# Scattering weighted expert rows to their tokens' places, and summing nine loaded rows in one operation

## The chip, the cores and the metric

One core of one Trainium2 chip runs the whole network in one launch. The metric is the device time of one execution in microseconds (us), and lower is better. The engines named below are PE (TensorE), DVE (VectorE), ACT (ScalarE), POOL (GpSimd) and SP (SyncE, which here only issues DMAs). Each engine runs its own program in order, and waits on semaphores that other engines or DMAs raise.

## The reference, cut to what matters

Two layers on an input of 4 x 2048 tokens of 256 values. Layer 0: layer norm, gated delta-rule attention with 16 heads, a residual, layer norm, a mixture of 32 experts (8 chosen per token) and a shared expert, a residual. Layer 1: layer norm, a state-space scan, a residual, layer norm, a quantized linear layer, a residual. What the change touches is the mixture. It isn't spelled out line by line here; in short, with `n` the normalized token:

```
topk_idx, topk_w = gate(n)                      # 8 of 32 experts, weights normalized, times 2.5
y[token] = sum over k of topk_w[k] * mlp(expert topk_idx[k], n)
x1[token] = x[token] + shared_mlp(n) + y[token] # layer 1 reads this
```

So each of 8192 tokens sends 8 rows of 256 float32 values (1 KB) to experts and gets 8 rows back.

## The kernel before, in words

Tokens go in `NB` = 16 blocks of 512 (4 sequences x 128). A chunk is a quarter of a block: 128 tokens, one on each partition. There are 64 chunks.

**First phase** (loop over `j` in every engine's program): projections, the delta rule, routing and the shared expert, block by block. The routing of block `p` ends on DVE with `positions(p)`: it computes each chosen row's place in an expert-sorted buffer in DRAM, `xs`, and writes it to `idx`, which raises `s_idx`. `weights(p)`, which selects the 8 gate weights into `wsel`, is called one iteration later, in the middle of the work for block `p + 1` (L1724; for the last block right behind `positions`). POOL (L897 to L906) sends the rows of `xn_r` (five blocks of buffer, `NR`) to `xs` by indirect DMA, 128 rows in each, 32 for a block and 512 in all. Each waits until the one before has landed (`s_scat`). The residual without the experts goes to `x1s` in DRAM.

**Second phase**: `xs` is worked in tiles of 256 rows, each of one expert. The first 11 blocks (`FIRST`) form the first half, with 207 tiles, the last 5 the second, with 111 (`NTH`); `NT` = 318. For each tile SP loads the rows (`xt`, six buffers) and the expert's weights (`wr`, six buffers, 384 KB); PE transposes (L627), multiplies up and gate (L638) and down (L646); ACT evicts, applies Silu (L1157), evicts the result `y2` (four buffers, `NY`) and issues its store to `ys`, a plain 256 KB block, on its own DMA queue (L1164). DVE multiplies gate and up (L1799). Each engine's `slots(n)` runs the next `n` tiles. SP starts the tiles when block 10's rows have been sent, and the second half's when all have.

**Third phase**: layer 1, block by block (loop over `i`), with the second half's tiles spread between its steps by `share`, about nine in an iteration, until all are done by `i` = 9. POOL fetches the eight rows of each token from `ys` by indirect DMA (L923, eight for each chunk, six chunks of buffer `yg`); `rows_of_y` has computed their places during the second phase. DVE's `combine` (L1841) adds them, weighted, to `x3` by eight operations a chunk (L1851). ACT loads `x3` from `x1s` (L1204). POOL starts a half's fetches when all its tiles have been stored. The order on DVE in an iteration: `scan`, two chunks of `combine` for block i+1, `quant_means`, `tail_means`, `tail_rows` (L1311 in it), `quant_rows`, and two chunks of `combine` for block i+2.

## Time and profile before

| what | value |
|---|---|
| median of 3 runs | 3273.55 us (3267.42 to 3277.67) |
| profiled execution, its own time | 3277.45 us |
| its span, first to last instruction | 3275.6 us |
| busy: PE, DVE, ACT, POOL | 80%, 65%, 48%, 32% |
| mean granted TensorE clock | 0.871 of full |

How to read it: shares are means over phases with different limits, so stretches of the trace matter more than the table. Tiles run from 1612 us; the fetches of the third phase start at 2298 us; its first scan is at 2405 us. Busy POOL time is descriptor work of indirect DMAs, not the transfer.

### The profile page before, as it was taken

Reading aid. Unit: us, or ns where it says so; the run is one execution under the profiler, and the core shown is the slowest. Engines: PE = TensorE matmul, PEld = TensorE weight load, DVE = VectorE, ACT = ScalarE, POOL = GpSimd, SP = SyncE. Lnnn points to the kernel's source line nnn. Section 1 sums busy time; section 2 is a strip of 40 time slices with the busy share of each in tenths; the row PEclk is TensorE's granted clock in tenths of the full one; section 3 lists DMA queues with packets and bytes.
Section 4 is the critical chain, followed back from the end, with each engine's and each line's share of the span. In section 5 each row is a group of like instructions: output and inputs, shape, how many; then the busy total and the mean of one; then the engine's idle time right before and its main releaser. Section 6 shows DMA issues by size and latency. Waiting matters only on the chain.

```text
span 3275.6 us, 109894 instructions
## 1 busy us (share of the span) xinstructions
PE 2618.4 (80%) x46188; PEld 1971.9 (60%) x46188; DVE 2134.0 (65%) x4701; ACT 1575.4 (48%) x2635; POOL 1056.1 (32%) x1028
## 2 busy tenths in 40 slices
PE   4578888788888888886799999999888888874354
PEld 2355555565555555655678888888766666652232
DVE  4878998888889988887332222222257676785665
ACT  5455545455555554552244444444464646552232
POOL 0000333233333333333221111110555565546660
PEclk8778888888888987887799999999899999987676
DMA  7000111111111111321379999999877777743331
GB/s 260 8 10 26 47 61 61 59 63 63 57 57 54 60 61 61 114 100 58 119 254 336 343 345 345 341 339 318 301 253 237 242 246 245 241 147 98 97 97 28
DMA packets 240351, 511.81 MB, mean 156 GB/s; under 512 B 38770, under 2 KB 63860, under 8 KB 239732
## 3 DMA queue, kind: packets, MB, share of 16 engines
q1 hardware_dynamic: 133396, 270.32, 24.8%
q0 software_dynamic: 49152, 134.28, 12.8%
q10 hardware_dynamic: 57312, 100.16, 8.4%
q8 instruction: 368, 6.03, 0.8%
q14 instruction: 123, 1.01, 0.1%
HBM read 303.82 MB, written 200.80 MB: 154 GB/s over the span
## 4 chain that ended last, share of the span: by engine, by line
PE 31%; DVE 24%; DMA 23%; issue 11%; SPq 5%; ACT 3%; POOL 2%; POOLq 0%; DVEq 0%; ACTq 0%
DMA yg<-scr_ys,idx_y 21%; PE ps L638 7%; DVE tmp L1499 6%; DVE tu L1502 5%; PE ps L390 4%; DVE conv L1423 4%; PE ps L646 4%; PE ps L420 2%; POOL yg L923 2%; PE ps L476 2%; PE ps L627 2%; PE ps L468 2%; SPq L875 1%; PE ps L500 1%; SPq L868 1%
## 5 line engine op out<-in xcount | busy, mean ns | idle before, releaser
L904 POOL DMA_INDIRECT scr_xs<-xn_r,idx x512 | 535.6, 1046 | 1700.9 <-DMA scr_xs<-xn_r,idx 1372.0
L923 POOL DMA_INDIRECT yg<-scr_ys,idx_y x512 | 520.2, 1016 | 441.7 <-DMA yg<-scr_ys,idx_y 279.5
L638 PE MATMUL ps<-xT,wr 128*128 128x256 f32 x2544 | 612.1, 384 | 0.0
L1799 DVE TENSOR_TENSOR h<-sg,ps 128x256 f32<-128x256 f32 x318 | 132.8, 420 | 642.8 <-ACT sg L1157 642.1
L638 PEld LDWEIGHTS ps<-xT,wr 128*128 128x128 f32 x2544 | 466.1, 192 | 65.0 <-issue 12.9
L646 PE MATMUL ps<-wr,h 128*128 128x256 f32 x1272 | 330.9, 383 | 42.6 <-ACT y L968 27.7
L1851 DVE SCALAR_TENSOR_TENSOR x<-yg,wsel,x 128x256 f32<-128x256 f32 x512 | 247.2, 485 | 151.9 <-DMA yg<-scr_ys,idx_y 132.6
L1157 ACT ACTIVATE sg<-ps 128x256 f32<-128x256 f32 x318 | 122.0, 384 | 374.5 <-PE ps L638 373.4
L646 PEld LDWEIGHTS ps<-wr,h 128*128 128x128 f32 x1272 | 242.1, 192 | 81.9 <-issue 32.6
L968 ACT ACTIVATE y<-ps 128x512 f32<-128x512 f32 x318 | 189.8, 597 | 186.5 <-PE ps L646 186.5
L1502 DVE TENSOR_TENSOR tu<-tu,tmp 128x60 f32<-128x60 f32 (+14 forms) x480 | 242.8, 506 | 16.5
L460 PE MATMUL ps<-sq,w_proj 128*128 128x512 f32 x512 | 249.7, 624 | 4.1 <-ACT raw L1009 1.5
L1499 DVE TENSOR_TENSOR tmp<-tu 128x60 f32<-128x60 f32 (+14 forms) x480 | 241.1, 502 | 13.4
L968 ACT ACTIVATE xT<-ps 128x512 f32<-128x512 f32 x382 | 224.9, 596 | 50.4 <-PE ps L377 30.0
L390 PE MATMUL ps<-nq,kne 32*32 32x64 f32 x8192 | 184.0, 252 | 75.6 <-issue 40.1
L390 PEld LDWEIGHTS ps<-nq,kne 32*32 32x32 f32 x8192 | 164.1, 130 | 97.2 <-issue 65.8
L627 PE MATMUL ps<-identity,xt 128*128 128x128 f32 x1272 | 194.6, 276 | 19.7 <-DMA xt<-scr_xs 19.3
L1423 DVE SCALAR_TENSOR_TENSOR conv<-raw,conv_w,conv 128x512 f32<-128x512 f32 x288 | 194.8, 744 | 16.7 <-ACT raw L1009 16.7
L627 PEld LDWEIGHTS ps<-identity,xt 128*128 128x128 f32 x1272 | 159.5, 142 | 57.4 <-DMA xt<-scr_xs 17.0
L420 PEld LDWEIGHTS ps<-r_sb,tt 32*32 32x32 f32 x8192 | 127.2, 144 | 108.2 <-DVE r_sb L1516 61.0
L420 PE MATMUL ps<-r_sb,tt 32*32 32x16 f32 x8192 | 134.7, 206 | 63.4 <-DVE r_sb L1516 37.6
L500 PE MATMUL ps<-xT,w_shared 128*128 128x512 f32 x256 | 150.4, 718 | 36.6 <-DVE oT L1643 35.5
(232 smaller groups left out, 4087.1 us busy)
## 6 DMA issues: line engine op xcount, KB each, us to landing
wr<-in_wexp SPq DMA_DIRECT2D x318, 384.0 KB, 4.7
xt<-scr_xs SPq DMA_DIRECT2D x318, 256.0 KB, 4.5
scr_ys<-y ACTq DMA_DIRECT2D x318, 256.0 KB
scr_xs<-zeros SPq DMA_DIRECT2D x128, 256.0 KB, 3.2
x_in<-in_x SPq DMA_DIRECT2D x64, 128.0 KB
x_res<-in_x SPq DMA_DIRECT2D x64, 128.0 KB
scr_xs<-xn_r,idx POOLq DMA_INDIRECT x512, 3.2
scr_x<-x_res SPq DMA_DIRECT2D x16, 512.0 KB, 4.3
```

The source lines that it names most:

```text
L390: last = pe.matmul(ps[quad(q), AP + g, b * 128 + e * 64:b * 128 + e * 64 + 64], kne[quad(q), e, g, at], nq[quad(q), i % 2, :, g, at], star ...
L420: last = pe.matmul(ps[quad(q), RU, D + u * HD:D + (u + 1) * HD], tt[quad(q), c // 2, :, (c % 2) * H + u], r_sb[quad(q), u * HD:(u + 1) * H ...
L460: last = pe.matmul(ps[:, bank, :], w_proj[:, k, w, g * P:(g + 1) * P], xT[:, k, :], start=k == 0, stop=k == G - 1)
L627: last = pe.transpose(ps[:, bank, k * TILE + r * P:k * TILE + (r + 1) * P], xt[:, t % NX, r, k * P:(k + 1) * P], identity[:])
L638: last = pe.matmul(ps[:, bank, half * TILE:(half + 1) * TILE], wr[:, t % NW, at:at + EI], xT2[:, t % NH, k, :], start=k == 0, stop=k == G - 1)
L646: last = pe.matmul(ps[:, bank, r * D:(r + 1) * D], h2[:, t % NH, r * P:(r + 1) * P], wr[:, t % NW, 2 * G * EI:], start=True, stop=True)
L904: nc.gpsimd.indirect_dma_start(xs[int(i >= FIRST)][:, :], bass.IndirectOffsetOnAxis(idx[:, i % NR, c, k:k + 1], 0), xn_r[:, i % NR, c, :], ...
L923: nc.gpsimd.indirect_dma_start(yg[:, n % NG, k, :], None, ys[h][:, :], bass.IndirectOffsetOnAxis(idx_y[:, i, c, k:k + 1], 0))\
L968: nc.scalar.activation(dst, src, func, **more).then_inc(s_xe[bank], 1)
L1423: last = V.scalar_tensor_tensor(dst, raw[:, n, :, k:k + TB], conv_w[:, n // G, n % G, k:k + 1], dst, ALU.mult, ALU.add)
L1499: sT.did(V.tensor_tensor(part, tu[:, :, j + 1:, j:j + 1].broadcast_to([P, 2, rows, j]), tu[:, :, j:j + 1, 0:j].broadcast_to([P, 2, rows, j ...
L1502: sT.did(V.tensor_tensor(tu[:, :, j + 1:, 0:j], tu[:, :, j + 1:, 0:j], part, ALU.add))
```

## The change

Expert results are no longer stored as plain blocks and fetched by index. Each row in `xs` becomes 280 values (`ROW`): 256 of data, the row's eight places, eight row numbers in `ys`, and eight weights. POOL's sends carry all of it. For each tile DVE's new `route_tile` compares the eight places with the tile's own, and so finds each row's number and weight, in four small operations. ACT evicts `y2` in two halves, each scaled by the weights, and POOL stores them to the tokens' places in `ys` by two indirect DMAs of 128 rows. POOL's program changes order: it sends 13 blocks, then stores tile by tile, with one send of the last three blocks after each of the first 96 stores. In the third phase SP loads a chunk's eight rows as one plain block of 1 MB, and the residual (128 KB) beside it as a ninth row, and DVE sums nine rows by one reduction. SP's loads of tiles and of chunks stand in one order. The index now follows `weights`, not `positions`; `rows_of_y` and ACT's `load_x3` go. In each half's `tables` a matrix product spreads the tiles' places to all partitions (`place`).

```diff
+ROW = D + 3 * TOPK
-    xs = [... [ROWS, D] ...]
-    ys = [... [NTH[h] * TILE, D] ...]
+    xs = [... [ROWS, ROW] ...]
+    ys = [... [SPARE + blocks * B * TB * TOPK, D] ...]
...
+            def slots(n):                       # SP
...
+                    load_tile(t)
...
+            def load_rows(n):
+                if n >= CHUNKS:
+                    return
+                i, c = n // NC, n % NC
+                h = int(i >= FIRST)
+                if n == NC * FIRST:
+                    slots(NT)
+                if n in (0, NC * FIRST):
+                    for m in range(NY):
+                        sp.wait_ge(s_ys[m], 32 * (-(-(sum(NTH[:h + 1]) - m) // NY)))
+                if n >= NG:
+                    sp.wait_ge(s_comb, n - NG + 1)
+                at = SPARE + (n - h * NC * FIRST) * P * TOPK
+                sp.dma_start(yg[:, n % NG, 0:TOPK, :].rearrange("p k d -> p (k d)"),
+                             ys[h][at:at + P * TOPK, :].rearrange("(p k) d -> p (k d)", k=TOPK))\
+                    .then_inc(s_yg[n % NG], 16)
+                sp.dma_start(yg[:, n % NG, TOPK, :], x1s[i][:, c * D:(c + 1) * D]).then_inc(s_yg[n % NG], 16)
+            slots(NTH[0] + 9 + NX)
+            for n in range(NG):
+                load_rows(n)
...
+            def send_rows(i, c, k):             # POOL
+                if c == 0 and k == 0:
+                    pool.wait_ge(s_idx, i + 1)
+                sent = (NC * i + c) * TOPK + k
+                if sent:
+                    pool.wait_ge(s_scat, 16 * sent)
+                nc.gpsimd.indirect_dma_start(
+                    xs[int(i >= FIRST)][:, :], bass.IndirectOffsetOnAxis(idx[:, i % NR, c, k:k + 1], 0),
+                    xn_r[:, i % NR, c, :], None).then_inc(s_scat, 16)
+            def store_tile(t):
+                pool.wait_ge(s_route, t + 1)
+                ring.emptied(pool, "YT", t)
+                if t >= 2:
+                    pool.wait_ge(s_ys[(t - 2) % NY], 32 * ((t - 2) // NY + 1))
+                for r in range(2):
+                    nc.gpsimd.indirect_dma_start(
+                        ys[int(t >= NTH[0])][:, :], bass.IndirectOffsetOnAxis(idx_t[:, t % NRT, r:r + 1], 0),
+                        y2[:, t % NY, r, :], None).then_inc(s_ys[t % NY], 16)
+            BESIDE = 3
+            for i in range(NB - BESIDE):
+                for c in range(NC):
+                    for k in range(TOPK):
+                        send_rows(i, c, k)
+            for t in range(NT):
+                store_tile(t)
+                if t < BESIDE * NC * TOPK:
+                    send_rows(NB - BESIDE + t // (NC * TOPK), t // TOPK % NC, t % TOPK)
...
             def tile_out(t):                    # ACT
+                act.wait_ge(s_route, t + 1)
                 if t >= NY:
-                    act.wait_ge(s_ys[t % NY], 16 * (t // NY))
-                empty("YT", t, y2[:, t % NY].rearrange("p r d -> p (r d)"))
+                    act.wait_ge(s_ys[t % NY], 32 * (t // NY))
+                bank = ring.filled(act, "YT", t)
+                for r in range(2):
+                    last = nc.scalar.activation(y2[:, t % NY, r, :], ps[:, bank, r * D:(r + 1) * D], ACT.Copy,
+                                                scale=of_row[:, t % NRT, r, 1:2])
+                last.then_inc(s_xe[bank], 1)
...
+            def route_tile(t):                  # DVE
+                st = sR
+                dve.wait_ge(s_xt[t % NX], 16 * (t // NX + 1))
+                if t >= NRT:
+                    dve.wait_ge(s_ys[t % NY], 32 * ((t - NRT) // NY + 1))
+                said = xt[:, t % NX, :, D:ROW].rearrange("p r (w k) -> p r w k", w=3)
+                st.did(V.tensor_tensor(hit[:], said[:, :, 0, :], place[:, t].unsqueeze(2).broadcast_to([P, 2, TOPK]),
+                                       ALU.is_equal))
+                st.wait(dve)
+                st.did(V.tensor_tensor(hit_of[:], said[:, :, 1:3, :], hit[:].unsqueeze(2)
+                                       .broadcast_to([P, 2, 2, TOPK]), ALU.mult))
+                st.wait(dve)
+                st.did(V.tensor_reduce(of_row[:, t % NRT], hit_of[:], AX.X, ALU.add))
+                st.wait(dve)
+                V.tensor_tensor(idx_t[:, t % NRT], of_row[:, t % NRT, :, 0], spare[:, t % NY], ALU.max).then_inc(s_route, 1)
...
+            def combine(i, c):
+                n = NC * i + c
+                dve.wait_ge(s_yg[n % NG], 32 * (n // NG + 1))
+                if c == 0 and i >= NX3:
+                    dve.wait_ge(s_store[i % 2], 64 * ((i - NX3) // 2 + 1))
+                V.tensor_reduce(x3[:, i % NX3, c, :], yg[:, n % NG].rearrange("p k d -> p d k"), AX.X, ALU.add)\
+                    .then_inc(s_comb, 1)
```

DVE calls `route_tile(t + 2)` behind `tile_step(t)` in its `slots`.

## Rows read from the trace of the kernel before

**Rows 1.** The page's chain that ended last: share of the span by line.
```profile
DMA yg<-scr_ys,idx_y 21%; PE ps L638 7%; DVE tmp L1499 6%; DVE tu L1502 5%; PE ps L390 4%; DVE conv L1423 4%; PE ps L646 4%; PE ps L420 2%; POOL yg L923 2%; PE ps L476 2%; PE ps L627 2%; PE ps L468 2%; SPq L875 1%; PE ps L500 1%; SPq L868 1%
```
**Rows 2.** The page's groups: busy, mean ns | idle before them, its releaser.
```profile
L1851 DVE SCALAR_TENSOR_TENSOR x<-yg,wsel,x 128x256 f32<-128x256 f32 x512 | 247.2, 485 | 151.9 <-DMA yg<-scr_ys,idx_y 132.6
```
**Rows 3.** Windows of the third phase: stretch, length, busy by engine, clock, DMA.
```profile
2405.00:2913.00 508.00, 431.44 (x2531) 336.65 (x2529) 359.90 (x746) 289.15 (x504) 295.05 (x292) 0.95 0.73 238
2963.00:3181.00 218.00, 98.67 (x579) 62.74 (x580) 147.83 (x296) 63.68 (x104) 133.76 (x130) 0.69 0.33 96
```
**Rows 4.** Windows of L638 alone: PE, PEld busy (count), clock, DMA share, GB/s.
```profile
1612.00:1735.00 123.00, 57.75 (x225) 44.02 (x226) 0.92 0.79 261
1750.00:2250.00 500.00, 308.40 (x1304) 234.88 (x1304) 1.00 0.99 342
```
**Rows 5.** Lines 1629 and 1638: min/median/max ns, first to last start.
```profile
L1629 DVE TENSOR_SCALAR idx<-pos x16: 180/180/427, 306.5 to 1670.6; 128x32 int32<-128x32 f32 x16
...
L1638 DVE TENSOR_REDUCE wsel<-tu x16: 1219/1220/1221, 337.6 to 1673.2; 128x32 f32<-128x1024 f32 x16
```
**Rows 6.** Windows of L904, the sends: POOL busy (count), clock, DMA share, GB/s.
```profile
307.00:1607.00 1300.00, 409.51 (x386) 0.84 0.19 65
1612.00:1707.00 95.00, 23.67 (x24) 0.93 0.76 248
1750.00:2236.00 486.00, 90.05 (x91) 1.00 0.99 342
```
**Rows 7.** Timeline of SP: start, duration; the first tile's load.
```profile
1612.45 0.37 SPq L871 DMA_DIRECT2D xt<-scr_xs  x1
```
**Rows 8.** Timeline of POOL: a send in a quiet moment, a fetch without a wait.
```profile
1658.84 0.96 POOL L904 DMA_INDIRECT scr_xs<-xn_r,idx  x1 [1.71 <-DMA scr_xs<-xn_r,idx]
...
2891.72 0.95 POOL L923 DMA_INDIRECT yg<-scr_ys,idx_y  x1 [0.30 <-issue]
```
**Rows 9.** Timeline of ACT: the store of tile 206, the first half's last.
```profile
2292.07 0.33 ACTq L1167 DMA_DIRECT2D scr_ys<-y  x1
```
**Rows 10.** The page's DMA queues: packets, MB, share of 16 engines' span.
```profile
q1 hardware_dynamic: 133396, 270.32, 24.8%
q0 software_dynamic: 49152, 134.28, 12.8%
q10 hardware_dynamic: 57312, 100.16, 8.4%
```
**Rows 11.** Timeline of DVE: a small operation.
```profile
1591.41 0.18 DVE L1613 RECIPROCAL wsum<-wsum 128x4 f32<-128x4 f32 x1
```
**Rows 12.** Groups of DVE from 0 to 60 us: two reductions of 128 values.
```profile
L1390 DVE TENSOR_REDUCE eye<-identity 128x32 f32<-128x128 f32 x1 | 0.4, 361 | 0.0
...
L1398 DVE TENSOR_REDUCE tile_no<-upto 128x1 f32<-128x128 f32 x1 | 0.3, 281 | 0.0
```
**Rows 13.** Timeline of DVE: the first sum of the third phase, the first scan.
```profile
2317.31 2.04 DVE L1851 SCALAR_TENSOR_TENSOR x<-yg,wsel,x 128x256 f32<-128x256 f32 x4 [6.25 <-DMA yg<-scr_ys,idx_y]
...
2405.10 0.48 DVE L1878 TENSOR_TENSOR_SCAN hs<-d_a,h_last,d_bx 128x128 f32<-128x128 f32 x1
```
**Rows 14.** Timeline of DVE: two tile steps of iteration 3, the scan of iteration 9.
```profile
2613.50 0.42 DVE L1799 TENSOR_TENSOR h<-sg,ps 128x256 f32<-128x256 f32 x1 [6.85 <-ACT sg L1157]
...
2631.35 0.41 DVE L1799 TENSOR_TENSOR h<-sg,ps 128x256 f32<-128x256 f32 x1
...
2913.23 0.49 DVE L1878 TENSOR_TENSOR_SCAN hs<-d_a,h_last,d_bx 128x128 f32<-128x128 f32 x1
```
**Rows 15.** Timeline of DVE: one iteration without tiles, from scan to scan.
```profile
3072.11 0.48 DVE L1878 TENSOR_TENSOR_SCAN hs<-d_a,h_last,d_bx 128x128 f32<-128x128 f32 x1
...
3080.22 4.22 DVE L1851 SCALAR_TENSOR_TENSOR x<-yg,wsel,x 128x256 f32<-128x256 f32 x8 [7.45 <-DMA yg<-scr_ys,idx_y]
3093.90 4.22 DVE L1851 SCALAR_TENSOR_TENSOR x<-yg,wsel,x 128x256 f32<-128x256 f32 x8 [9.45 <-DMA yg<-scr_ys,idx_y]
...
3128.38 0.48 DVE L1878 TENSOR_TENSOR_SCAN hs<-d_a,h_last,d_bx 128x128 f32<-128x128 f32 x1
```

More of the change, by code:

```diff
@@ L103, in network_kernel @@
     NQ = -(-max(NTH) // P)
+    NY = 4
+    SPARE = NY * TILE
     ROWS = E * CAP + E * TILE
-    xs = [nc.dram_tensor(f"scr_xs{h}", [ROWS, D], F32, kind="Internal").ap() for h in range(HALVES)]
-    ys = [nc.dram_tensor(f"scr_ys{h}", [NTH[h] * TILE, D], F32, kind="Internal").ap() for h in range(HALVES)]
+    xs = [nc.dram_tensor(f"scr_xs{h}", [ROWS, ROW], F32, kind="Internal").ap() for h in range(HALVES)]
+    ys = [nc.dram_tensor(f"scr_ys{h}", [SPARE + blocks * B * TB * TOPK, D], F32, kind="Internal").ap()
+          for h, blocks in enumerate((FIRST, NB - FIRST))]
     x1s = nc.dram_tensor("scr_x1", [NB, P, NC * D], F32, kind="Internal").ap()
@@ L319, in network_kernel @@
         s_ys = [sem(f"s_ys{n}") for n in range(NY)]
-        s_x3 = [sem(f"s_x3{n}") for n in range(NX3)]
-        s_yg = [sem(f"s_yg{n}") for n in range(4)]
+        s_yg = [sem(f"s_yg{n}") for n in range(NG)]
         s_comb = sem("s_comb")
@@ L326, in network_kernel @@
         s_hs = sem("s_hs")
-        s_store = sem("s_store")
-        s_d3, s_dq = sem("s_d3"), sem("s_dq")
+        s_store = [sem(f"s_store{n}") for n in range(2)]
+        s_d3, s_dq, s_dR = sem("s_d3"), sem("s_dq"), sem("s_dR")
         constants = ((identity[:], ident), (a_log[:], alog),
@@ L530, in tables @@
                 done(pe.transpose(ps[0:8, bank, 0:P], tab_f[:].rearrange("p w q -> p (w q)"), identity[:]), bank)
+                pe.wait_ge(s_diag, h + 1)
+                bank = into("BC", h)
+                done(pe.matmul(ps[:, bank, 0:NQ * P], ones_all[:], diag[:].rearrange("p q n -> p (q n)"),
+                               start=True, stop=True), bank)
             for j in range(-2, NB):
@@ L892, in _ @@
-            sp.wait_ge(s_store, 64 * NB)
+            def slots(n):
+                for _ in range(n):
+                    t = next(tiles, None)
+                    if t is None:
+                        return
+                    if t == NTH[0]:
+                        sp.wait_ge(s_ends[1], 16 * E)
+                        sp.wait_ge(s_scat, SENT * NB)
+                    load_tile(t)
+                    if t == EARLY + 8:
+                        load_res(NB)
+                        for dst, src in later:
+                            sp.dma_start(dst, src).then_inc(s_later, 16)
+                    if t % 4 == 3 and 0 <= t // 4 - EARLY // 2 < E:
+                        clear_end(1, t // 4 - EARLY // 2)
@@ new lines, in combined @@
+            def combined(i, c, run):
+                load_rows(NC * i + c + NG)
+                run(2)
+            tiles = iter(range(NT))
+            slots(NTH[0] + 9 + NX)
+            for n in range(NG):
+                load_rows(n)
+            share = Share(slots, SL, 22)
+            for c in range(NC):
+                combined(0, c, slots)
+                slots(1)
+            slots(2)
+            combined(1, 0, slots)
+            combined(1, 1, slots)
+            slots(3)
+            for i in range(NB):
+                share(1)
+                if i + 1 < NB:
+                    combined(i + 1, 2, share)
+                    combined(i + 1, 3, share)
+                share(11)
+                if i + 2 < NB:
+                    share(1)
+                    combined(i + 2, 0, share)
+                    combined(i + 2, 1, share)
+                share(1)
@@ L895, in _ @@
+            for n in range(2):
+                sp.wait_ge(s_store[n], 64 * NB // 2)
         @block.gpsimd
         def _(pool):
-            for i in range(NB):
-                pool.wait_ge(s_idx, i + 1)
+            def send_rows(i, c, k):
[7 more added lines that the diff above has]
+                    xn_r[:, i % NR, c, :], None).then_inc(s_scat, 16)
@@ L954, in route_rows @@
                     act.wait_ge(s_scat, SENT * (p - NR + 1))
-                rows("route", p, xn_r[:, p % NR], x_res)
+                rows("route", p, xn_r[:, p % NR, :, 0:D], x_res)
             def tail_rows(i):
@@ L1692, in tables @@
                 dve.sem_inc(s_tab, 1)
+                bank = ring.filled(dve, "BC", h)
+                t0 = sum(NTH[:h])
+                st.did(V.tensor_scalar(place[:, t0:t0 + NTH[h], 0], ps[:, bank, 0:NTH[h]], in_tile[:, 0:1], None,
+                                       ALU.add))
+                V.tensor_scalar(place[:, t0:t0 + NTH[h], 1], ps[:, bank, 0:NTH[h]], in_tile[:, 1:2], None,
+                                ALU.add).then_inc(s_xe[bank], 1)
+                st.wait(dve)
+                ring.emptied(dve, "BC", h)
             for j in range(-2, NB):
@@ L1836, in _ @@
                     quantize(qa0, qb0, qc0, G * D // QB, sQ, slots).then_inc(s_wqr, 1)
[L1837 removed]
                 slots((NTH[0] - EARLY) // NB)
             slots((NTH[0] - EARLY) % NB - 6)
[L1841 removed]
+            def combine(i, c):
                 n = NC * i + c
[L1843 to L1856 removed]
+                dve.wait_ge(s_yg[n % NG], 32 * (n // NG + 1))
[3 more added lines that the diff above has]
+                    .then_inc(s_comb, 1)
             def combine_between(i, c, run=slots):
[L1859 to L1862 removed]
+                combine(i, c)
+                run(2)
             def tail_means(i):
```

162 lines of the change are left out of this document (53 added, 109 removed).

## The prediction

> **What bounds the kernel now.** I read the chain of waits first. Its largest item is the fetch of expert rows, 21% of the span [rows 1], which is what the change removes. The chain follows POOL's queue back from the end, though; that doesn't say that anyone waited for it. So the second view is the groups: DVE, the only reader, sat idle for fetched rows for 132.6 us in all [rows 2], in 18 waits. That is the most that the fetches can cost directly. By the timeline of DVE five of the waits, 42.8 us together, lie between the first sum at 2317.31 and the first scan at 2405.10 [rows 13]; the other 90 us lie behind the scan of iteration 9 at 2913.23 [rows 14], where no tiles are left: about two in each iteration there, as the 7.45 and 9.45 us in the one from 3072.11 to 3128.38 [rows 15]. Between those scans, nine iterations of 56.46 us, DVE waits for practically no fetch: PE is busy 85%, and from 2613.50 to 2632 DVE runs without a gap up to the scan that PE waits for [rows 3, 14].
>
> Then the second phase, by windows. From 1750 to 2250 L638 runs 1304 times, eight a tile, so 3.07 us a tile, at full clock with the DMA engines 99% busy [rows 4]. Last, POOL's sends, because the change puts the tiles' stores behind them: 386 in 1300 us of the first phase, one in 3.37 us; one in 3.96 while tiles start; one in 5.34 beside saturated DMA [rows 6]. Between them POOL waits only for the landing of the one before: in a quiet moment 1.71 us, so 2.67 a send [rows 8]. POOL is thus late already: tiles start at 1612.45 [rows 7], and 416 sends (13 blocks) take until about 1717, of which now nobody takes notice, since 352 suffice for the first half.
>
> **The change part by part.**
>
> *The first store.* The index now follows `weights`: block 0's is ready when L1638 has ended, 337.6 + 1.2 + 0.2 = 339.0 instead of 306.5 [rows 5]. A send carries 1120 bytes a row instead of 1024; 9% more of the transfer, which is the smaller part of 2.4 us to landing, I take as +0.05: 3.42 us. At 1612 there are (1612 - 339) / 3.42 = 372 sends done. The other 44 of the 416 go partly beside the first tiles' loads (five at 3.96), then in quiet (39 at 2.67, since the tiles stall): 124 us, so the first store is issued at 1736. Four `y2` buffers, one PSUM bank for results and three for gates allow PE eight tiles by then; before, it had done 225 / 8 = 28 by 1735 [rows 4]. So some 20 tiles, 61 us, are lost here. Ends: 1716 with no dearer sends; with +0.15 a send 1773.
>
> *96 tiles with a send beside each.* POOL's queue is now two stores and one send for a tile. Back to back an indirect DMA takes 0.95 + 0.30 = 1.25 us [rows 8], so three take 3.75, the lower end. The upper end is the pace of one send in saturated DMA, 5.34 [rows 6], since a send still waits for the one before. Between them the DMA load decides. From the queues [rows 10] one MB takes all 16 engines 3.00 us on q1 (SP), 3.12 on q0 (POOL), 2.75 on q10 (ACT): with 0.680 MB of loads, 0.262 of stores moved from q10 to q0, and 0.143 of a send, a tile takes 2.04 + 0.82 + 0.45 = 3.31 us of DMA (before 1.97 + 0.72, and 0.41 for each send). At 4.2 us a tile that is a share of 0.79, and at 0.76 sends went at 3.96: the two agree near 4.2. 96 x 4.2 = 403 us. The tiles follow the stores, as buffers come free no sooner.
>
> *The other 111 tiles of the half.* POOL needs 2.5 us for two stores, plus the landing of the tile before last; DMA 2.86; PE 3.07. Three limits so close cost something: I take 3.15, with ends 3.07 and 3.5. 350 us. The half's last store is then at 1736 + 403 + 350 = 2489, against 2292 [rows 9]: **+197 us** (with all low ends +126, with all high ends +382).
>
> *The third phase's start.* Chunks come as plain blocks, 1 MB in some 5 us (3.0 of transfer and 1.7 for landing [rows 8, 10]); the first is asked for when DVE is ready for it, and six follow at once. From there to the first scan stand 21 tiles and some products, about 76 us of PE at 3.07 a tile, plus one load: 82 against 94: **-12 us** (ends -43, all five waits, and 0).
>
> *The reduction.* It reads 2304 values, each 1 KB from the last one read. Nearest rows: 128 values read 128 bytes apart took 361 ns, 128 contiguous ones 281 [rows 12], and 1024 contiguous ones 1220 [rows 5]. The contiguous slope is (1220 - 281) / 896 = 1.05 ns a value over 147 ns; the strided row gives (361 - 147) / 128 = 1.67. So 2.56 us at one end and 4.0 at the other; the access is strided, so I take 4.0. Eight operations take 4.22 now [rows 15]: a gain of 0.2 a chunk, not 1.7. The Trainium skill ("Advanced Engine Details and Errata", SBUF Cachelines) states a penalty where each access falls on another 16-byte line, which every one here does. The two rows agree with it; without it the sum would be 58 us lower, the third rival below.
>
> *Routing a tile on DVE.* Four operations of 16 to 64 values, each near 0.18 us [rows 11] and 0.03 between them: 0.82 a tile. In the second phase this lies in DVE's idle time (128 of 500 us busy there). In the iterations with tiles it doesn't: from 2613.50 to the scan DVE has no gap, and five tile steps lie in it [rows 14], hence five routings, 4.1 us, less 0.4 for two sums: +3.7 an iteration, which delays the scan and PE with it. Nine iterations: **+33 us** (ends 0, if tiles shift to where DVE idles, and 66, at nine routings).
>
> *Without tiles.* The 90 us of waits go. What is late next is DVE itself, without gaps in 56.3 - 16.9 = 39.4 us an iteration [rows 15]; the second half's last store lands well before DVE asks for its rows. **-91 us** with the small gain of the sums (ends -127 with the contiguous price, and -70 if a load of 5 us comes late in four iterations).
>
> *Put at nothing.* `rows_of_y` goes and the row numbers come: DVE idles beside tiles, and the added 0.2 us a block in the first phase stands against an operation moved. ACT's two half evictions cost 0.2 us more a tile, on an engine half idle. SP's wait for a sum before a chunk's load holds up tile loads queued behind it, but these wait for buffers that the tile step after the same sum frees; six tiles are loaded ahead. Larger clears (280 for 256 KB) lie in the quiet first phase.
>
> **Sum**: 197 - 12 + 33 - 91 = +127 on the profiled execution's 3277.45 (span 3275.6, so 1.9 around it; 3.9 above the median): **3404 us**.
>
> **The rivals.**
> 1. *DMA saturates beside the stores.* If landings keep to 5.34 us, as beside full tiles before [rows 6], the 96 tiles take 513 instead of 403: 3514 us. For it: three queues' work now meets in two, and a send stands behind two stores in its own queue. Against: at 5.34 us a tile the load is only 0.62.
> 2. *The sends keep the quiet pace.* This one ends on the other side. If sends go at 2.67 us in the first phase, 416 are done at 1450, before the first tile; nothing stalls below 3.06 us a send ((1612 - 339) / 416). The 96 tiles at 3.75 then cost 66, the rest 9: 75 - 12 + 33 - 91 = +5, or 3282 us, and below the time before from there on with any cheaper sum. For it: many sends show 1.7 us of waiting already. Against: the mean of 386 is 3.37, with nothing in the change that helps them.
> 3. *The strided reduction costs as a contiguous one*, 2.56 us: 1.44 less on two chunks in nine iterations and on 22 chunks after, 58 us: 3346. For it: the strided row has 32 sums of four, and the extra may be one per sum. Against: 256 sums would pay for that too, some 0.6 us.
> 4. *The iterations with tiles are bound by fetches*, as the chain has it. Then they fall to PE's busy 85%, 48 us: -77 instead of +33: 3294 us. Against: DVE hardly waits for a fetch there.
>
> **How the numbers follow.** The forecast 0.53, rivals 0.18, 0.09, 0.12 and 0.08. Its own range is 3350 to 3470; with rivals 1 and 3, and part of 4 and 2, 3305 to 3530. About 0.3%, 10 us, is what a measurement can tell from no change. Rival 2 is split between faster and the same, 4 is slower by a little or the same: faster 0.06, same 0.06, slower 0.88.
>
> **What would show it.** In the profile after: POOL's first store near 1736 and PE nearly idle from about 1640 until then; sends and stores in a rhythm of about 4.2 us for 96 tiles; the first half's last store near 2490; the reduction near 4.0 us; scans 60 us apart with tiles and 39 without; no DVE waits for chunks of over 2 us but the first. A first store before 1650, or stores faster than 3.8 us from the start, would prove the main step wrong; scans 48 us apart would prove the chain of waits right against me.

## The result and the profile after

The changed kernel takes 3478.33 us (median of 9 runs, 3470.44 to 3502.58) against 3267.76 us (10 runs, 3260.56 to 3277.67): the ratio is 1.0654 with an interval of 1.0627 to 1.0682, so 6.5% slower. The forecast was 3404 us with a range of 3305 to 3530, and slower with a chance of 0.88. The profiled execution took 3487.11 us with a span of 3485.0, which is 209.4 more than before's 3275.6.

I cut both spans at the same four places: the first half's last store, the first scan, the scan of iteration 9, the end.

| stretch | before, us | after, us | measured | forecast |
|---|---|---|---|---|
| start to the half's last store | 2292.07 | 2540.63 | +248.6 | +197 |
| from there to the first scan | 113.0 | 115.6 | +2.5 | -12 |
| nine iterations with tiles | 508.1 | 556.6 | +48.4 | +33 |
| scan 9 to the end | 362.4 | 272.2 | -90.1 | -91 |
| sum | | | +209.4 | +127 |

Now the rows behind it. The windows of POOL's sends (L968) in the kernel after, as [rows 6] of before: stretch, length, busy (count), clock, DMA share, GB/s.
```profile
340.00:1612.00 1272.00, 395.63 (x368) 0.83 0.20 68
1612.00:1650.00 38.00, 11.04 (x11) 0.81 0.64 209
1650.00:1752.00 102.00, 35.25 (x37) 0.59 0.18 64
1752.00:2178.00 426.00, 93.37 (x97) 0.92 0.79 258
```
A send takes 3.46 us in the first phase (1272 / 368) and 2.76 in the stall from 1650 to 1752, when PE runs nothing. PE's gate matmuls (L651, as L638 in [rows 4]) in the kernel after show how far it came by then: 64 at eight a tile are eight tiles.
```profile
1612.00:1735.00 123.00, 18.17 (x64) 13.95 (x64) 0.67 0.33 110
1735.00:1752.00 17.00, 0.00 (x0) 0.00 (x0) 0.50 0.13 51
```
POOL's timeline in the kernel after shows the end of that stall, as [rows 8]: the last two sends still wait 1.75 us each for a landing; the first store goes out at 1752.64, and from there stores and sends follow each other every 1.27 us.
```profile
1748.66 0.96 POOL L968 DMA_INDIRECT scr_xs<-xn_r,idx  x1 [1.76 <-DMA scr_xs<-xn_r,idx]
1751.38 0.96 POOL L968 DMA_INDIRECT scr_xs<-xn_r,idx  x1 [1.75 <-DMA scr_xs<-xn_r,idx]
1752.64 0.96 POOL L978 DMA_INDIRECT scr_ys<-y,idx_t  x1 [0.30 <-issue]
1753.91 0.96 POOL L978 DMA_INDIRECT scr_ys<-y,idx_t  x1 [0.30 <-DMA scr_xs<-xn_r,idx]
1755.18 0.96 POOL L968 DMA_INDIRECT scr_xs<-xn_r,idx  x1 [0.30 <-issue]
...
2540.63 0.96 POOL L978 DMA_INDIRECT scr_ys<-y,idx_t  x1 [2.12 <-DMA scr_ys<-y,idx_t]
```
The row at 2540.63 is the 414th store, tile 206's second: the half's end, as [rows 9]. The windows of the stores alone (L978) in the kernel after, with the same columns as for the sends, give the pace beside sends and behind them.
```profile
1752.00:2178.00 426.00, 186.12 (x194) 0.92 0.79 258
2178.00:2550.00 372.00, 217.10 (x226) 1.00 0.89 296
```
That is 4.39 us a tile with a send in each, and 3.29 without. What POOL and ACT waited for behind the sends (kernel after, waits from 2178 to 2550: total, times, longest) is the landing of stores, with the DMA engines at 0.89:
```profile
ACT y L1228 <- DMA scr_ys<-y,idx_t: 138.1, 87, 4.1
POOL scr_ys L978 <- DMA scr_ys<-y,idx_t: 97.0, 70, 3.4
```
The third phase of the kernel after in DVE's timeline, as [rows 13 to 15]: its only wait for a chunk, the first and the tenth scan, and one iteration without tiles, 38.5 us long.
```profile
2569.46 4.02 DVE L1928 TENSOR_REDUCE x<-yg 128x256 f32<-128x2304 f32 x1 [14.95 <-DMA yg<-scr_x]
...
2656.20 0.48 DVE L1949 TENSOR_TENSOR_SCAN hs<-d_a,h_last,d_bx 128x128 f32<-128x128 f32 x1
...
3212.77 0.48 DVE L1949 TENSOR_TENSOR_SCAN hs<-d_a,h_last,d_bx 128x128 f32<-128x128 f32 x1
...
3251.66 0.48 DVE L1949 TENSOR_TENSOR_SCAN hs<-d_a,h_last,d_bx 128x128 f32<-128x128 f32 x1
3290.17 0.48 DVE L1949 TENSOR_TENSOR_SCAN hs<-d_a,h_last,d_bx 128x128 f32<-128x128 f32 x1
```
The page's groups of the kernel after have the sum, as [rows 2] and [rows 12]: 4.10 us for 2304 values, and 15.0 us of waiting in all, where eight operations a chunk had waited 132.6.
```profile
L1928 DVE TENSOR_REDUCE x<-yg 128x256 f32<-128x2304 f32 x64 | 261.6, 4101 | 15.0 <-DMA yg<-scr_x 15.0
```
And the page's chain of the kernel after, as [rows 1]: the fetches' 21% are gone from it, and the program is slower. Stores and sends stand in it now.
```profile
DMA scr_ys<-y,idx_t 8%; DVE tmp L1564 6%; DMA scr_xs<-xn_r,idx 5%; POOL scr_ys L978 5%; DVE tu L1567 5%; DVE conv L1488 4%; PE ps L399 4%; DVE x L1928 3%; PE ps L651 3%; PE ps L429 2%; POOL scr_xs L968 2%; PE ps L485 2%; PE ps L753 2%; PE ps L713 1%; PE ps L659 1%
```

### The profile page after: what moved, and what is told of

Its sections match the earlier page's. It is cut to its first block, busy times and chain, and to the rows that moved or that the text cites. A ratio compares the mean times of both kernels' runs of the same rounds, so it can differ in the third digit from the quotient of the medians.

```text
span 3485.0 us, 111586 instructions
## 1 busy us (share of the span) xinstructions
PE 2698.7 (77%) x46192; PEld 2001.9 (57%) x46192; DVE 2293.3 (66%) x5499; ACT 1640.7 (47%) x2953; POOL 1156.0 (33%) x1152
## 4 chain that ended last, share of the span: by engine, by line
DVE 33%; PE 24%; DMA 15%; issue 14%; POOL 7%; ACT 6%; SPq 0%; POOLq 0%; ACTq 0%; DVEq 0%
DMA scr_ys<-y,idx_t 8%; DVE tmp L1564 6%; DMA scr_xs<-xn_r,idx 5%; POOL scr_ys L978 5%; DVE tu L1567 5%; DVE conv L1488 4%; PE ps L399 4%; DVE x L1928 3%; PE ps L651 3%; PE ps L429 2%; POOL scr_xs L968 2%; PE ps L485 2%; PE ps L753 2%; PE ps L713 1%; PE ps L659 1%
## 5 line engine op out<-in xcount | busy, mean ns | idle before, releaser
L968 POOL DMA_INDIRECT scr_xs<-xn_r,idx x512 | 535.3, 1045 | 1393.2 <-DMA scr_xs<-xn_r,idx 1030.1
L978 POOL DMA_INDIRECT scr_ys<-y,idx_t x636 | 620.5, 976 | 677.6 <-DVE idx_t L1871 227.9
L651 PE MATMUL ps<-xT,wr 128*128 128x256 f32 x2544 | 625.6, 390 | 0.0
L659 PE MATMUL ps<-wr,h 128*128 128x256 f32 x1272 | 351.5, 400 | 246.0 <-ACT y L1228 223.2
L1228 ACT ACTIVATE y<-ps,of_row 128x256 f32<-128x256 f32 x636 | 266.9, 471 | 571.0 <-DMA scr_ys<-y,idx_t 451.8
L651 PEld LDWEIGHTS ps<-xT,wr 128*128 128x128 f32 x2544 | 477.8, 197 | 69.1 <-issue 12.9
L1928 DVE TENSOR_REDUCE x<-yg 128x256 f32<-128x2304 f32 x64 | 261.6, 4101 | 15.0 <-DMA yg<-scr_x 15.0
L640 PE MATMUL ps<-identity,xt 128*128 128x128 f32 x1272 | 202.8, 285 | 25.8 <-DMA xt<-scr_xs 21.2
L640 PEld LDWEIGHTS ps<-identity,xt 128*128 128x128 f32 x1272 | 167.4, 147 | 62.9 <-issue 18.8
L429 PE MATMUL ps<-r_sb,tt 32*32 32x16 f32 x8192 | 134.5, 207 | 58.2 <-DVE r_sb L1581 36.1
```

Of the source, the lines that this page charges most:

```text
L429: last = pe.matmul(ps[quad(q), RU, D + u * HD:D + (u + 1) * HD], tt[quad(q), c // 2, :, (c % 2) * H + u], r_sb[quad(q), u * HD:(u + 1) * H ...
L640: last = pe.transpose(ps[:, bank, k * TILE + r * P:k * TILE + (r + 1) * P], xt[:, t % NX, r, k * P:(k + 1) * P], identity[:])
L651: last = pe.matmul(ps[:, bank, half * TILE:(half + 1) * TILE], wr[:, t % NW, at:at + EI], xT2[:, t % NH, k, :], start=k == 0, stop=k == G - 1)
L659: last = pe.matmul(ps[:, bank, r * D:(r + 1) * D], h2[:, t % NH, r * P:(r + 1) * P], wr[:, t % NW, 2 * G * EI:], start=True, stop=True)
L968: nc.gpsimd.indirect_dma_start(xs[int(i >= FIRST)][:, :], bass.IndirectOffsetOnAxis(idx[:, i % NR, c, k:k + 1], 0), xn_r[:, i % NR, c, :], ...
L978: nc.gpsimd.indirect_dma_start(ys[int(t >= NTH[0])][:, :], bass.IndirectOffsetOnAxis(idx_t[:, t % NRT, r:r + 1], 0), y2[:, t % NY, r, :], ...
```

## The experiments

The theory: the second phase is paced by POOL's one queue, whose transfers wait for one another's landing, not by DMA bandwidth; the third phase pays for the routing on DVE; and the fetches of the kernel before cost what DVE waited for them, which has to do with how many are in flight and not with where the rows lie. The first three runs take the queue apart, the next three DVE, the next two the fetches, the last two join what helped. Each ratio is to the kernel before on the same chip. Its median differs from chip to chip (3267.8 to 3281.4 us), so a gain "by the ratios" below is a difference of two ratios, and it is uncertain by some 11 to 17 us. Single profiles differ as well: in five kernels with the same first phase and the same sends the first store goes out between 1751.8 and 1772.5 us.

**Two blocks more of sends beside tiles.** BESIDE is the number of blocks whose sends go beside tiles.
```diff
-BESIDE = 3
+BESIDE = 5
```


> The changed kernel with five blocks' sends beside the tiles' stores instead of three, so that POOL's first store follows 352 sends, not 416. Theory (the stores' place in POOL's program costs the time): the 352 sends end at about 341 + 352 x 3.46 = 1558, so nothing stalls, the first store comes with the first tile's result near 1632 instead of 1753; then 160 tiles (not 96) at 4.44 us and 47 at 3.29: the half's last store at 1632 + 710 + 155 = 2497 instead of 2540. 43 us less, 3435 us. Rival (the tiles are slow because of DMA traffic, whatever the order): no change, 3478 us, since the same bytes move. A second rival (the stall alone counts, sends beside tiles cost nothing): 120 us less, 3358.

Measured: 3446.39 us, ratio 1.0527 (1.05 to 1.0554). The windows of this kernel's stores and then of its sends, in the stretch in which they run together:
```profile
1632.00:2348.00 716.00, 307.00 (x320) 0.95 0.81 260
...
1632.00:2349.00 717.00, 153.24 (x160) 0.95 0.81 260
```
The first store comes at 1631.9, so the stall was the wait for the first phase's sends. But now 160 tiles go at 4.48 us, and of the 121 us won at the start 41 are left at the first chunk's load (2519.3 against 2560.7). The two terms of the sum trade as the theory has it: by the ratios the gain is 42 us, for 43 expected.

**Two sends in flight.** Sends alternate between two semaphores, and each waits for the one before last.
```diff
-s_scat = sem("s_scat")
+s_scat = [sem(f"s_scat{n}") for n in range(2)]
...
-                if sent:
-                    pool.wait_ge(s_scat, 16 * sent)
+                if sent >= 2:
+                    pool.wait_ge(s_scat[sent % 2], 16 * (sent // 2))
...
-.then_inc(s_scat, 16)
+.then_inc(s_scat[sent % 2], 16)
```


> The changed kernel with two sends in flight instead of one (two semaphores in turn; each send waits for the one before last). Theory (POOL's waiting for each send's landing makes both losses): in the first phase the sends keep up with the indices, 416 are done near 1540, so the first store comes with the first tile near 1632; beside tiles the rhythm falls from 4.44 to the issue time of three, 3.75 to 3.9; then 3.29 as now: the half's last store near 1632 + 370 + 365 = 2367 instead of 2540, 173 us less: 3305 us. Rival (saturated DMA sets the rhythm beside stores): only the stall of some 120 us goes, 3358 us. Rival (order doesn't matter): 3478.

Measured: 3328.31 us, ratio 1.0158 (1.0125 to 1.0191). The windows of this kernel's sends, here L970:
```profile
340.00:1612.00 1272.00, 437.27 (x416) 0.84 0.21 73
1612.00:2100.00 488.00, 92.22 (x96) 0.97 0.87 287
```
All 416 sends are done before the first tile, at a DMA share of 0.21, where the 368 of the kernel after took 0.20. The stall goes (first store at 1645.7), and the 96 tiles take 3.97 us each instead of 4.40, near the 3.8 us of three issues. Three quarters of the loss are gone (1.0654 to 1.0158), by a wait that moved by one transfer: 162 us by the ratios for 173 expected, since the first store was 14 us later than forecast and each of the 96 tiles 0.1 us slower. Saturation (rival 1) would have kept the pace of the landings; it is rejected.

**Four tiles' stores in flight.** Eight result buffers, and POOL waits for tile t-4's stores.
```diff
-    NY = 4
+    NY = 8
...
-                if t >= 2:
-                    pool.wait_ge(s_ys[(t - 2) % NY], 32 * ((t - 2) // NY + 1))
+                if t >= 4:
+                    pool.wait_ge(s_ys[(t - 4) % NY], 32 * ((t - 4) // NY + 1))
```


> The changed kernel with eight result buffers instead of four, and four tiles' stores in flight instead of two. Theory (behind the sends, 111 tiles at 3.29 us are slowed by stores that have not landed: ACT waits 138 us for them, POOL 97): they fall to PE's 3.07 to 3.1, 22 us less; the first four more results during the stall let PE do 12 tiles instead of 8, but POOL stores them no sooner; the 96 tiles with sends stay at 4.44, since there the send's landing sets the rhythm: 3456 us. Rival (DMA traffic at 0.89 sets 3.29): no change, 3478. Rival (buffers set the rhythm beside sends too): 96 x 0.5 = 48 us less on top, 3408.

Measured: 3451.68 us, ratio 1.052 (1.0501 to 1.054). The windows of this kernel's stores, beside the sends and in three stretches behind them:
```profile
1752.00:2178.00 426.00, 180.34 (x188) 0.92 0.79 254
2200.00:2300.00 100.00, 73.43 (x77) 1.00 0.99 350
2300.00:2400.00 100.00, 63.30 (x66) 1.00 0.97 328
2400.00:2500.00 100.00, 64.34 (x66) 1.00 0.95 312
```
and of all its engines behind the sends (length, then PE, PEld, DVE, ACT, POOL):
```profile
2200.00:2400.00 200.00, 200.00 (x1058) 176.32 (x1057) 70.86 (x330) 113.49 (x266) 136.73 (x143) 1.00 0.98 339
```
Behind the sends POOL first stores what has gathered in the eight buffers, at 2.60 us a tile (100 x 2 / 77) and then settles at 3.03 (100 x 2 / 66) instead of 3.29. PE has no pause there, so 3.03 is PE's own pace, as the theory expected. POOL's waits for landings shrink to 3.0 us in 150. So the 3.29 were the small number of stores in flight. The 111 tiles take 318 us instead of 366, and the gain by the ratios is 44 us, twice the 22 expected: the theory left out that POOL first catches up with PE. Beside the sends nothing changes (4.35 us a tile for 4.40). As the same queues reach a DMA share of 0.99, the 0.79 beside the sends was no limit.

**Contiguous additions instead of the strided sum.**
```diff
-                V.tensor_reduce(x3[:, i % NX3, c, :], yg[:, n % NG].rearrange("p k d -> p d k"), AX.X, ALU.add)\
-                    .then_inc(s_comb, 1)
+                got = yg[:, n % NG].rearrange("p k d -> p (k d)")
+                for half in (4, 2, 1):
+                    s3.did(V.tensor_tensor(got[:, 0:half * D], got[:, 0:half * D], got[:, half * D:2 * half * D],
+                                           ALU.add))
+                    s3.wait(dve)
+                V.tensor_tensor(x3[:, i % NX3, c, :], got[:, 0:D], yg[:, n % NG, TOPK, :], ALU.add)\
+                    .then_inc(s_comb, 1)
```


> The changed kernel with the nine rows summed by four contiguous additions (1024, 512, 256 and 256 values) in place of the one strided reduction. Theory (the reduction is dear for its strided reads, 4.10 us; additions take 1.22 + 0.69 + 0.42 + 0.42 + gaps = 2.85): 1.25 less on two chunks in each of nine iterations with tiles, 22 us, and about 5 us in each of six iterations without tiles, until ACT's chain takes over: 50 us less, 3428 us. Rival (with tiles the pace is PE's): 28 us less, 3450. Rival (a sum of nine rows costs the same however it is read): no change.

Measured: 3452.55 us, ratio 1.0534 (1.0489 to 1.058). DVE's timeline of this kernel: the first and the tenth scan, one chunk's sum, and an iteration without tiles.
```profile
2674.51 0.48 DVE L1954 TENSOR_TENSOR_SCAN hs<-d_a,h_last,d_bx 128x128 f32<-128x128 f32 x1
...
3213.01 0.48 DVE L1954 TENSOR_TENSOR_SCAN hs<-d_a,h_last,d_bx 128x128 f32<-128x128 f32 x1
...
3250.07 2.40 DVE L1930 TENSOR_TENSOR yg<-yg 128x1024 f32<-128x1024 f32 x3
3252.50 0.42 DVE L1933 TENSOR_TENSOR x<-yg 128x256 f32<-128x256 f32 x1
...
3283.05 0.48 DVE L1954 TENSOR_TENSOR_SCAN hs<-d_a,h_last,d_bx 128x128 f32<-128x128 f32 x1
3316.62 0.48 DVE L1954 TENSOR_TENSOR_SCAN hs<-d_a,h_last,d_bx 128x128 f32<-128x128 f32 x1
```
A chunk takes 2.82 us instead of 4.10. A block has four chunks, and DVE sums two right behind a scan and two ahead of the next, so it has 5.1 us less to do in each iteration. Without tiles nearly all of it arrives: 33.6 us for 38.5. With tiles the nine iterations take 538.5 us, 59.8 each: 2.0 less. The rest became waiting: DVE's waits for ACT's gates rise from 124.1 to 151.2 us in the nine. So the theory's 2.5 (two sums) came out near, but not because only two sums count: four fell, and less than half of their time arrived. The whole gain is 43 us by the trace from the first scan on and 39 by the ratios, between the theory's 50 and the rival's 28. A strided reduction was replaced by contiguous additions here; whether the stride or the 256 short sums made it dear, no run separates.

**Routing done three times over.** The product and the sum of the routing are issued three times: four small operations more a tile.
```diff
+                for again in range(2):
+                    st.did(V.tensor_tensor(hit_of[:], said[:, :, 1:3, :], hit[:].unsqueeze(2)
+                                           .broadcast_to([P, 2, 2, TOPK]), ALU.mult))
+                    st.wait(dve)
+                    st.did(V.tensor_reduce(of_row[:, t % NRT], hit_of[:], AX.X, ALU.add))
+                    st.wait(dve)
```


> The changed kernel with four more small operations in each tile's routing on DVE (the product and the sum done three times, with the same results). Theory (in the iterations with tiles DVE's path to the scan is without gaps and five routings lie in it): 0.82 us more a tile, 4.1 us more in each of nine iterations: 61.8 becomes 66, 37 us more in all, and nothing in the second phase, where DVE has room: 3515 us. Rival (PE or ACT sets the pace of these iterations): no change there. Rival (routing also delays the tiles of the second phase, as POOL waits for it): 207 x 0.82 us more, over 3600.

Measured: 3541.51 us, ratio 1.0804 (1.0772 to 1.0837). DVE's timeline of this kernel: the first scan, the first of the four added operations of one tile and the operation that follows the four, and the tenth scan.
```profile
2675.57 0.48 DVE L1955 TENSOR_TENSOR_SCAN hs<-d_a,h_last,d_bx 128x128 f32<-128x128 f32 x1
...
2821.44 0.19 DVE L1870 TENSOR_TENSOR hit_of<-xt,hit 128x32 f32<-128x32 f32 x1
2822.33 0.19 DVE L1875 TENSOR_REDUCE of_row<-hit_of 128x4 f32<-128x32 f32 x1
...
3287.10 0.48 DVE L1955 TENSOR_TENSOR_SCAN hs<-d_a,h_last,d_bx 128x128 f32<-128x128 f32 x1
```
The four take 0.89 us, so nine tiles got 8.0 us more, and an iteration takes 67.9 us instead of 61.8. Of the 8.0 us 6.1 arrive, the worth of seven routings and not of five. The other 2 went into DVE's waits for gates, which fall from 124.1 to 106.2 us in the nine. Without tiles (38.5) nothing changes. In the second phase nothing changes either, which rejects the last rival: from the first store to the half's last one it is 790 us, for 788 in the kernel after. By the ratios the kernel is 49 us slower, for 37 expected.

**Routing ahead of the product.** In the third phase only, the routing of tile t+2 is issued before tile t's product, for which DVE often waits.
```diff
+                    if third and t + 2 < NT:
+                        route_tile(t + 2)
                     if t < NT:
                         tile_step(t)
-                    if t + 2 < NT:
+                    if not third and t + 2 < NT:
                         route_tile(t + 2)
```


> The changed kernel, but in the third phase the four routing operations of tile t+2 are issued ahead of tile t's product on VectorE instead of behind it (the second phase is left as it is). In one iteration of the changed kernel VectorE waits for ScalarE's gate of a tile five times of nine (2.92, 0.82, 1.45, 1.60 and 6.37 us). Theory, that an iteration is a chain that goes back and forth between VectorE and TensorE, so that whatever VectorE does behind a product that it waited for is on the path and whatever it does before such a product is beside TensorE: five routings of 0.82 us move under these waits, 4 us an iteration; scans 58 us apart instead of 61.8, 3478 - 36 = 3442 us. Rival, that VectorE's total work in an iteration counts, wherever it stands (its waits then grow by as much elsewhere): scans 61.8 apart and 3478. Iterations without tiles 38.5 in both.

Measured: 3452.91 us, ratio 1.0545 (1.0501 to 1.059). DVE's timeline of this kernel: the first and the tenth scan.
```profile
2646.61 0.48 DVE L1954 TENSOR_TENSOR_SCAN hs<-d_a,h_last,d_bx 128x128 f32<-128x128 f32 x1
...
3184.82 0.48 DVE L1954 TENSOR_TENSOR_SCAN hs<-d_a,h_last,d_bx 128x128 f32<-128x128 f32 x1
```
The nine iterations take 538.2 us, 59.8 each: 2.0 less than in the kernel after, early and late alike, and half of the 4 that the theory expected. DVE's waits for gates fell with it, from 124.1 to 104.5 us in the nine. Neither theory is right alone: half of the routing that moved found room in the waits. By the ratios the kernel gains 36 us, as much as the theory said. But 8 us of its profile's gain lie before the half's last store (2532.6 for 2540.6), nearly all of it a part that the edit doesn't touch, so the iterations are the better witness.

**Four fetches in flight, in the kernel before.** Nothing of the change is in this run.
```diff
-landed = fetched - (3 if i < FIRST else 2)
+landed = fetched - 4
```


> The kernel before, with four fetches in flight instead of three (first half) or two (second): only the wait of each fetch changes. Theory (of the fetches only DVE's 132.6 us of waits can be had, and they come from POOL waiting for landings, not from the indexed form): 32 fetches take 40 to 45 us instead of 51 to 54, so iterations without tiles fall from 56 to some 43 us; 75 us less there and 15 at the start, 3180 us, without any part of the change. Iterations with tiles stay at 56.5. Rival (indexed fetches are bound by the DMA side, so plain blocks are needed): 3268 us, no change. Rival (the chain of waits is right for the iterations with tiles): another 75 us less, about 3105.

Measured: 3200.57 us, ratio 0.9778 (0.9754 to 0.9802). The page's group of the sums in this kernel, as [rows 2]:
```profile
L1851 DVE SCALAR_TENSOR_TENSOR x<-yg,wsel,x 128x256 f32<-128x256 f32 x512 | 247.3, 485 | 70.7 <-DMA yg<-scr_ys,idx_y 51.3
```
DVE's waits for fetches fall from 132.6 to 51.3 us, and the time by 2.2%, 73 us for the 90 expected. Iterations with tiles stay at 56.2 us. Those without took 53 to 56 us between the scans from 2963.15 to 3181.71 in the kernel before; here they take 42.2, but for one of 50.2. Rival 4 of the prediction and the chain's 21% are rejected: where tiles are left, a fetch costs next to nothing (56.46 us an iteration for 56.24). And plain blocks weren't needed to win 64 of the 90 us behind the scan of iteration 9.

**Six fetches in flight, in the kernel before**, with eight semaphores in place of four.
```diff
-s_yg = [sem(f"s_yg{n}") for n in range(4)]
+s_yg = [sem(f"s_yg{n}") for n in range(8)]
...
-landed = fetched - (3 if i < FIRST else 2)
+landed = fetched - 6
```


> The kernel before with six fetches in flight. With four in flight DVE still waited 51 us for rows. Theory (POOL's issue, 1.25 us a fetch, is the floor: 32 fetches in 40 us): iterations without tiles fall from 42.2 to about 40, DVE's own 39.4 being next; 10 us less than with four: 3190 us. Rival (four already saturate what landing allows): 3200.

Measured: 3196.42 us, ratio 0.9743 (0.9721 to 0.9765). The same group of this kernel's page:
```profile
L1851 DVE SCALAR_TENSOR_TENSOR x<-yg,wsel,x 128x256 f32<-128x256 f32 x512 | 247.1, 485 | 59.1 <-DMA yg<-scr_ys,idx_y 39.8 <-issue 0.2
```
DVE waits 12 us less than with four in flight, but the iterations without tiles stay as they were (42.1 us for the 40 expected). Four and six can't be told apart by their intervals.

**Two sends, deep stores and contiguous additions together** (the three edits above, on the changed kernel).

> The changed kernel with two sends in flight, eight result buffers with four tiles' stores in flight, and the nine rows summed by contiguous additions, together. Theory (the three costs are separate): 150 us less for the sends as measured, 39 for the sum as measured, and 22 for the stores, 8 more if the 96 tiles fall from 3.97 to 3.85: 3478 - 219 = 3260 us, about the kernel before, since the routing in the iterations with tiles (some 45 us) and the wait for sends beside tiles (some 75 us) stay. Rival (with the sends faster, DMA saturates and the deeper stores give nothing): 3290.

Measured: 3246.8 us, ratio 0.99 (0.9874 to 0.9927). The three gains add up: in ratios 1.0654 - 0.0496 - 0.0134 - 0.012 = 0.9904. Together they are 247 us, for 219 expected. Iterations with tiles take 60.4 us, and DVE's waits for gates are 156.8 us in the nine, more than the kernel after's 124.1.

**The same with the routing ahead of the product.**

> The changed kernel with two sends in flight, eight result buffers with four tiles' stores in flight, and four contiguous additions for the sum (3247 us), and the routing ahead of the product in the third phase. By the theory 3247 - 36 = 3211, scans 57.5 apart with tiles; by the rival 3247. In either case not below the 3196 of the kernel before with six fetches in flight.

Measured: 3199.3 us, ratio 0.9771 (0.9745 to 0.9797). DVE's timeline of this kernel, the first scan and the tenth:
```profile
2443.79 0.48 DVE L1963 TENSOR_TENSOR_SCAN hs<-d_a,h_last,d_bx 128x128 f32<-128x128 f32 x1
...
2955.34 0.48 DVE L1963 TENSOR_TENSOR_SCAN hs<-d_a,h_last,d_bx 128x128 f32<-128x128 f32 x1
```
An iteration with tiles takes 56.8 us on average, 3.6 less than in the run before it and as much as in the kernel before (56.46). Here nearly the whole 4 us of the routing that moved are won, where alone it was half: DVE's waits for gates fall from 156.8 to 122.6 us. By the ratios the gain is 42 us, for 36 expected. The changed kernel, mended in four places, comes to the time of the kernel before with its fetches' number changed.

## Why the prediction was right, and where it was off

**The stall before the first store: right.** POOL had done 379 sends by 1650, and PE had done eight tiles, as forecast. The first store was 17 us late (1752.6 for 1736). A send cost 3.46 us and not 3.42, so 48 of the 416 were left at 1612 and not 44; and eleven of them, not five, went beside the first tiles' loads, in 38 us and not 20. The other 37 went in the quiet at 2.76, about as forecast (39 at 2.67). Two sends in flight take the stall away, so its cause is shown. The ends given for this step don't come out of its own rates: with no dearer sends the first store is at 1720 and not 1716, which changes little in the low end of the sum.

**4.2 us a tile: the mechanism right, the size off.** The measured pace is 4.40 (1752.6 to the last send at 2175.0), at just the DMA share that I had worked out, 0.79. I sought the pace at which sends and DMA load agree; it is better counted from POOL's queue. Three issues take 3.8 us, and POOL waited 72 times for a send's landing, 1.06 us on average, which is 0.76 more than a plain issue: 55 us over 97 sends, 0.57 a tile. Here the sum lost 19 us. Rival 1's 5.34 wasn't reached. The run with two sends (3.97 at a DMA share of 0.87) shows that the landings were the reason and bandwidth wasn't.

**3.15 us for the other 111: the same.** 3.29 were measured, 16 us more over the stretch. I had three limits close together (2.5 + landing, 2.86, 3.07) and added 0.08 for their meeting. The landings of two tiles' stores in flight were worth more, 0.26: with four tiles' in flight the pace settled at 3.03, PE's own.

**The start, -12: wrong in sign.** DVE's waits for chunks fell from 42.8 to 15.0 us, as I had it, and the way from the last store to the first scan still became 2.5 us longer. The step that failed took this stretch for PE's alone, 21 tiles at its pace plus one load. The first chunk's load was issued 20 us after the last store, in SP's queue behind the tiles' loads. DVE was busy 52.1 us in this stretch instead of 35.4, mostly by 25 routings, which I had counted only for the nine iterations; it waited 7.2 us for tiles' rows, for which it hadn't waited before, and 39.2 us for gates, for 35.7.

**Routing, +33: the mechanism right, the size too low.** I counted five of nine routings, because DVE waits for gates before the others. The run with routing three times over shows that seven or so count. The waits between scan 0 and scan 9 show that the others didn't vanish in DVE's waits either. In the kernel before:
```profile
DVE h L1799 <- ACT sg L1157: 126.3, 44, 7.6
...
PE ps L751 <- DVE d_bx L1874: 36.1, 9, 4.7
```
and in the kernel after, in the same stretch:
```profile
DVE h L1878 <- ACT sg L1220: 124.1, 44, 8.4
...
PE ps L764 <- DVE d_bx L1945: 40.6, 9, 4.6
```
DVE was busy 57 us longer in these nine iterations (417.4 us for 360.0), 48 us of it arrived in the time, and its waits for gates stayed where they were, 14 us an iteration. PE, whose products come ahead of those gates, waits for DVE in turn, for the scan's input above all (40.6 us for 36.1). That the gates are late for this reason is argued here and not shown.

Another part of the 48 us is TensorE's clock, for which the prediction had no term. The window from scan 0 to scan 9 in the kernel after, as the first of [rows 3], has PE busy for 460.69 us where the kernel before has 431.39, with the same matmuls (a few records are missing), and a granted clock of 0.91 where it was 0.95. Below it, from PE's timeline in the kernel after, are eight quantized-layer matmuls without a wait ahead of them and the next eight, behind a wait for DVE:
```profile
2656.20:3212.77 556.57, 460.69 (x2524) 352.94 (x2522) 417.36 (x809) 309.76 (x584) 167.81 (x166) 0.91 0.62 210
...
2787.08 1.99 PE L753 MATMUL ps<-w_quant,quantT 128*128 128x256 f32 x8
...
2793.06 1.12 PE L744 MATMUL ps<-bias_row,ones_all 1*128 1x512 f32 x2 [0.95 <-DVE x L1957]
2794.11 3.68 PE L753 MATMUL ps<-w_quant,quantT 128*128 128x256 f32 x8
```
From 2794.2 to 2797.6 the granted clock is 0.51 of full, the lower of its two levels (1.2 GHz), and the eight take 3.68 us instead of 1.99. With the routing ahead of the product PE is busy 446.8 us at 0.94, so 14 of the 18 us which that run wins in the nine iterations are PE's shorter busy time. So of the 48 us 29 are PE's longer busy time and 19 its longer idle time. How much of the lower clock the routing alone causes isn't separated.

What remains open is why moving the routing ahead of the wait gives 2.0 us alone and 3.6 where sums, stores and sends are mended too. There were more waits to move it under, 156.8 us for 124.1; which instructions decide it wasn't settled.

**The sum of nine rows: right.** 4.10 us for a forecast 4.0, so rival 3 (2.56) is rejected. By the Trainium skill ("Advanced Engine Details and Errata", SBUF Cachelines) reads that each fall on another line are penalised. This trace agrees: 1.78 ns a value here (4101 / 2304), 1.19 where the values are contiguous (1220 / 1024, [rows 5]). That the stride alone makes the difference isn't shown.

**Without tiles: right, by 5 us of luck.** -90.1 for -91, and 38.5 us an iteration for 39.4 forecast from DVE's busy time alone. But only 84.8 us of the fetch waits lie behind the scan of iteration 9, in 12 waits, and not 90: the eighteenth wait, of 5.0 us, lies within the nine iterations. Rival 2 fell with 3.46 us a send.

The three errors that count, +52, +15 and +15, point the same way: each place where I let two limits meet, or let work vanish in a wait, came out dearer. Of the terms put at nothing one was misread: a quarter of the clears (31 of 128) run beside tiles, between 1750 and 2230 in the kernel before. At 24 KB more in each that is 0.8 MB, some 2 us of DMA work.

## What to carry to other kernels

A wait's total on the reading engine, not its share in the chain, bounds what a change can win; here 21% of the span in the chain stood for 133 us of waits, and 2.2% of the time went with one or two more transfers in flight. Before an indirect transfer is moved to a queue, count the queue: issues at their back-to-back time plus the landings it waits for, and first ask whether one more in flight takes the landing away. And an engine's idle time inside a loop between two engines is little room for new work that is put behind its waits: of 8.0 us added there 6.1 arrived. The same kind of work ahead of the wait found room, for 2.0 to 3.6 us an iteration. If the other engine is TensorE, look at its granted clock too, since its longer waits can be followed by slower matmuls.

## What the runs showed of the hardware that I had not expected

Scattered stores cost the DMA engines no more than plain ones. The two rows below are of the DMA queues: q0 in the kernel after from 2200 to 2530, where it carries only scattered stores, and q10 in the kernel before from 1750 to 2230, where it carries only ACT's plain stores (packets, MB, share of 16 engines).
```profile
q0 software_dynamic: 9603, 26.23, 20.1%
...
q10 hardware_dynamic: 22479, 40.93, 22.3%
```
That is 2.53 us of all 16 engines a MB for the scattered (0.201 x 330 / 26.23) and 2.62 for the plain.

In the kernel after TensorE's granted clock fell to 0.51 one us behind a wait of only 0.95 us, and eight matmuls took 3.68 us instead of 1.99.

A second indirect transfer in flight took most of the landing from POOL's path: POOL's waits for landings fell from 859 to 245 us between 340 and 1612, with 416 sends instead of 368, at a DMA share of 0.21 against 0.20. And nine rows are added faster by contiguous additions (1792 values in 2.40 us and 256 in 0.42) than by one strided operation over the same values (4.10 us).
